# A gated cross-attention layer: context and K/V of two blocks ahead of the first LayerNorm

## What was changed

The context and the K/V weights of blocks 0 and 1 are loaded before x; Wv for the magnitudes is loaded behind the first W1 tiles. K and V of both blocks are projected in the preamble before x is turned, so the slots of block 0 have no K and V left. The largest magnitude of the context is taken at the start of VectorE's program and not with that of Wv, which moves from slot 1 to slot 2, and its unit from slot 2 to slot 3. LN1: ScalarE sums sequences 0, 2 and 4 and VectorE takes 1, 3, 5, 6, 7 (before: ScalarE the odd ones, VectorE the even ones). The order of copies, scales and splits around it is new.

```diff
-        slot_units = {-2: [(0, "K", 0), (0, "K", 1), (0, "M", 0), (0, "V", 0), (0, "V", 1)],
+        slot_units = {-2: [(0, "K", 0), (0, "K", 1), (0, "V", 0), (0, "V", 1), (1, "K", 0), (1, "K", 1),
+                           (1, "V", 0), (1, "V", 1), (0, "M", 0)],
                       -1: [(0, "Q", 0), (1, "M", 0), (0, "Q", 1)]}
...
-            slot_units[s] = [(c, "K", 0), (c, "K", 1)]
+            slot_units[s] = [(c, "K", 0), (c, "K", 1)] if c > 1 else []
...
-            slot_units[s + 3] = [(c, "V", 0), (c, "V", 1)]
+            slot_units[s + 3] = [(c, "V", 0), (c, "V", 1)] if c > 1 else []
...
-        slot_units[2] = [MAX_V] + slot_units[2]
+        slot_units[3] = [MAX_V] + slot_units[3]
...
+            sp.dma_start(ctx_sb[:], ctx_t).then_inc(ctx_in, 16)
+            load_wkv(0)
+            load_wkv(1)
             for b in range(4):
                 sp.dma_start(x_rows[:, b, :], x_tok[b]).then_inc(x_in[b], 16)
             load_wq(0)
-            load_wkv(0)
-            sp.dma_start(ctx_sb[:], ctx_t).then_inc(ctx_in, 16)
             for b in range(4, B):
                 sp.dma_start(x_rows[:, b, :], x_tok[b]).then_inc(x_in[b], 16)
             load_wq(1)
-            load_wkv(1)
-            sp.dma_start(wv_all, wv).then_inc(wv_in, 16)
...
             for n in range(NSTAGE):
                 load_tile(n)
+            sp.dma_start(wv_all, wv).then_inc(wv_in, 16)
...
# ScalarE
-            ln1_sums(1)
-            ln1_sums(3)
+            copy_unit(0, "K", 0)
+            ln1_sums(0)
+            copy_unit(0, "K", 1)
+            ln1_sums(2)
+            copy_unit(1, "K", 0)
             ln1_root(0)
-            copy_unit(0, "K", 0)
-            copy_unit(0, "K", 1)
-            ln1_sums(5)
-            for m in range(4):
+            copy_unit(1, "K", 1)
+            ln1_sums(4)
+            for m in range(3):
                 copy_xn(m)
             split_hi(0)
-            for m in range(4, KC):
+            for m in range(3, KC):
                 copy_xn(m)
-            ln1_sums(7)
             ln1_root(1)
             copy_unit(0, "Q", 0)
-            for m in range(KC, 2 * KC):
+            for m in range(KC, KC + 5):
                 copy_xn(m)
             split_hi(1)
+            for m in range(KC + 5, 2 * KC):
+                copy_xn(m)
...
# VectorE
-            ln1_stats(0)
-            ln1_stats(2)
+            ctx_magnitude()
+            ln1_stats(1)
+            copy_v(0, 0)
+            copy_v(0, 1)
+            ln1_stats(3)
+            ln1_norm(0)
+            ln1_stats(5)
             dve.wait_ge(consts_made, 4)
             largest(0)
-            ln1_norm(0)
-            ln1_stats(4)
+            copy_v(1, 0)
+            copy_v(1, 1)
+            ln1_stats(6)
             scale(0)
             for m in range(3):
                 xn_low(m)
-            ln1_stats(6)
+            ln1_stats(7)
+            split_lo(0)
             for m in range(3, KC):
                 xn_low(m)
-            split_lo(0)
-            copy_v(0, 0)
-            copy_v(0, 1)
             ln1_norm(1)
             largest(1)
-            for m in range(KC, 2 * KC):
+            for m in range(KC, KC + 4):
                 xn_low(m)
             scale(1)
+            for m in range(KC + 4, 2 * KC):
+                xn_low(m)
             split_lo(1)
...
# TensorE
-            project(0, "K", 0)
-            project(0, "K", 1)
-            project(0, "M", 0)
+            for unit in slot_units[-2]:
+                project(*unit)
             turn_x(0)
-            project(0, "V", 0)
-            project(0, "V", 1)
             project(0, "Q", 0)
             turn_x(1)
             project(1, "M", 0)
```

More of the change, by code:

```diff
@@ L575, in ln1_sums @@
             def ln1_sums(b):
+                n = b // 2
                 act.wait_ge(x_in[b], 16)
-                if b > 1:
-                    act.wait_ge(ln1_act, b // 2)
+                if n:
+                    act.wait_ge(ln1_act, n)
                 nc.scalar.activation(scratch, x_rows[:, b, :], ACT.Copy, accum_out=sums[:, 0, b:b + 1])\
                     .then_inc(act_own, 1)
-                act.wait_ge(act_own, b // 2 * 2 + 1)
+                act.wait_ge(act_own, 2 * n + 1)
                 nc.scalar.mul(tiny[:, 7, b:b + 1], sums[:, 0, b:b + 1], -1.0 / H).then_inc(act_own, 1)
-                act.wait_ge(act_own, b // 2 * 2 + 2)
+                act.wait_ge(act_own, 2 * n + 2)
                 nc.scalar.activation(scratch, x_rows[:, b, :], ACT.Square, bias=tiny[:, 7, b:b + 1],
@@ L834, in split_lo, with ctx_magnitude @@
                                                ALU.mult, ALU.subtract).then_inc(w_lo, 1)
+            def ctx_magnitude():
+                dve.wait_ge(ctx_in, 16)
+                link(nc.vector.tensor_reduce(wm[:, NJOB:NJOB + 1], region_c[:], AX.X, ALU.max,
+                                             apply_absolute_value=True))
             def v_magnitudes():
-                dve.wait_ge(ctx_in, 16)
                 dve.wait_ge(wv_in, 16)
-                nc.vector.tensor_reduce(wm[:, NJOB:NJOB + 1], region_c[:], AX.X, ALU.max, apply_absolute_value=True)
                 link(nc.vector.tensor_reduce(wm[:, NJOB + 1:NJOB + 2], wv_all, AX.X, ALU.max,
@@ L867, in ln1_norm @@
                 hs = slice(half * HB, (half + 1) * HB)
[L868 to L872, removed]
+                own, summed = ((slice(1, HB, 2), slice(0, HB, 2)), (slice(HB + 1, B), slice(HB, HB + 1)))[half]
+                nc.vector.tensor_scalar(tiny[:, 7, own], mv[:, own, 0], -1.0, None, ALU.mult)
+                nc.vector.tensor_scalar(tiny[:, 0, own], mv[:, own, 1], LN_EPS, None, ALU.add)
+                dve.wait_ge(ln1_act, 2 + half)
+                nc.vector.tensor_scalar(tiny[:, 0, summed], sums[:, 1, summed], 1.0 / H, LN_EPS, ALU.mult, ALU.add)\
                     .then_inc(ln1_var, 1)
@@ L982, in _ @@
                         copy_v(c, half)
-                if s == 2:
+                if s == 3:
                     attn_scale()
@@ L988, in _ @@
                     largest(job_slot[s])
-                if s == 1:
+                if s == 2:
                     v_magnitudes()
```

## The computation

```python
def layer(x, ctx):                      # x: 8 x 100 x 1024, ctx: 8 x 100 x 256 (first 100 rows of 722)
    q = layernorm(x) @ Wq.T
    k, v = split(ctx @ Wkv.T)
    a = softmax(causal(q k^T / 8)) @ v  # 16 heads
    x = x + tanh(g_xattn) * (a @ Wout.T)
    h = gelu(bitlinear(layernorm(x), W1))          # W1: 4096 x 1024
    return x + tanh(g_ffn) * bitlinear(h, W2)      # W2: 1024 x 4096

def bitlinear(x, w):                    # activations to 8 bits by row, weights to -1, 0, 1
    s = 127 / max(abs(x), axis=-1);  t = 1 / mean(abs(w))
    return (round(x * s) / s) @ (clip(round(w * t), -1, 1) / t).T
```

## Where the time went without the edit

| | |
|---|---|
| median of three runs | 490.61 us (489.98 to 492.72) |
| profiled execution | 490.17 us, span 488.4 us |
| granted TensorE clock, mean | 0.995 |
| TensorE busy | 432.9 us, 89% of the span |
| VectorE / ScalarE / GpSimd busy | 289.2 / 261.7 / 156.0 us |
| HBM | 81.82 MB read, 3.28 MB written, 174 GB/s |

### Its profile

How to read it: one execution, slowest core, us unless ns; L and a number is a source line. 1 busy time by engine, 2 the same in 40 slices (tenths; PEclk the granted TensorE clock), 3 DMA queues, 4 the chain that set the end, 5 groups by cost and what they waited for, 6 DMA issues and landing times.

```text
span 488.4 us, 8053 instructions
## 1 busy us (share of the span) xinstructions
PE 432.9 (89%) x2950; PEld 266.9 (55%) x2950; DVE 289.2 (59%) x600; ACT 261.7 (54%) x584; POOL 156.0 (32%) x144
## 2 busy tenths in 40 slices
PE   0676999997988889879899999999998789999996
PEld 0355575665665657646556665455443356565553
DVE  2587784867879898862222843879787564112211
ACT  3464767767666767865367883677666450000000
POOL 1202021111257777851000002478659650000000
PEclk9998999999999999999999999999999999999999
DMA  7960486887239868679459633549997962200010
GB/s 224 290 252 3 150 284 236 313 280 292 85 132 327 296 210 289 218 238 372 176 172 343 231 117 130 160 148 255 214 206 232 230 126 49 81 34 34 36 53 36
DMA packets 51752, 92.19 MB, mean 189 GB/s; under 512 B 29664, under 2 KB 31712, under 8 KB 51584
## 3 DMA queue, kind: packets, MB, share of 16 engines
q1 hardware_dynamic: 51712, 91.67, 58.8%
HBM read 81.82 MB, written 3.28 MB: 174 GB/s over the span
## 4 chain that ended last, share of the span: by engine, by line
PE 54%; DVE 21%; DMA 7%; ACT 6%; issue 5%; POOL 4%; SPq 2%; ACTq 0%; POOLq 0%; DVEq 0%
PE pair L1186 21%; PE pair L1388 17%; PE pair L1216 4%; PE pair L1351 3%; DMA region_c<-ctx_t 3%; DVE region_w L901 2%; POOL region_i L517 2%; DVE wm L800 2%; PE bank L1266 2%; DVE region_w L833 2%; PE pair L1210 2%; DVE h_part L1066 2%; ACT region_aw L732 2%; POOL region_i L537 2%; DMA stage<-w 2%
## 5 line engine op out<-in xcount | busy, mean ns | idle before, releaser
L1351 PE MATMUL pair<-region_w,region_q 128*128 128x512 fp8e4 (+1 forms) x448 | 88.3, 379 | 1.2 <-ACT region_aw L732 1.1
L517 POOL TENSOR_SCALAR region_i<-stage,wtot 128x1024 int16<-128x1024 f32 x64 | 74.7, 1178 | 46.0 <-DVE region_w L901 26.2
L1186 PE MATMUL pair<-region_x,region_w 128*128 128x400 f16 x384 | 69.0, 333 | 7.2 <-ACT region_h L612 4.8
L553 POOL TENSOR_TENSOR region_q<-region_q,srcp 100x400 f32<-100x400 f32 x32 | 38.1, 1189 | 114.7 <-DVE srcp L963 114.7
L1186 PE MATMUL pair<-region_aw 128*128 128x400 f16 x384 | 66.8, 333 | 3.2 <-DVE region_aw L955 3.2
L1351 PEld LDWEIGHTS pair<-region_w,region_q 128*128 128x128 bf16 (+1 forms) x448 | 38.9, 98 | 46.2 <-ACT region_aw L732 1.8
L1186 PEld LDWEIGHTS pair<-region_x,region_w 128*128 128x128 f16 x384 | 36.6, 98 | 36.4 <-ACT region_h L612 8.4
L1186 PEld LDWEIGHTS pair<-region_aw 128*128 128x128 f16 x384 | 37.1, 98 | 29.8 <-issue 2.1
L631 ACT ACTIVATE region_i<-stage 128x1024 bf16<-128x1024 f32 x45 | 47.7, 1060 | 4.8 <-DMA stage<-w 3.3
L1153 DVE TENSOR_TENSOR region_q<-pair,region_q 128x384 f32<-128x384 f32 (+1 forms) x16 | 9.2, 575 | 62.5 <-PE pair L1388 61.1
L1388 PE MATMUL pair<-region_aw,region_w 128*128 128x416 bf16 x256 | 45.2, 339 | 0.0
(11 more groups left out here) (153 smaller groups left out, 657.4 us busy)
## 6 DMA issues: line engine op xcount, KB each, us to landing
stage<-w SPq DMA_DIRECT2D x120, 512.0 KB, 4.5
region_w<-wq SPq DMA_DIRECT2D x8, 512.0 KB, 4.7
region_w<-wout SPq DMA_DIRECT2D x8, 512.0 KB, 5.5
region_w<-x_tok SPq DMA_DIRECT2D x8, 400.0 KB
region_x<-x_t SPq DMA_DIRECT2D x4, 800.0 KB, 6.4
region_w<-wkv SPq DMA_DIRECT2D x8, 256.0 KB, 4.4
out_t<-region_q SPq DMA_DIRECT2D x8, 208.0 KB, 1.9
out_t<-region_q SPq DMA_DIRECT2D x8, 192.0 KB, 1.9
```

Source lines behind the costliest of these rows:

```text
L517: nc.gpsimd.tensor_scalar(wint[:, int_slot(t), :], stage_tile(n), wtot[:, p // 2, 2:3], 0.0, ALU.mult, ALU.add).then_inc(w_int, 1)
L553: nc.gpsimd.tensor_tensor(sm[:, g % NSM], sm[:, g % NSM], srcp[:, g % 2, :].to_broadcast([S, HB, S]), ALU.mult).then_inc(normed, 1)
L1186: last = nc.tensor.matmul(out, wk[a], xk[b], start=(k == first and n == 0), stop=(k == final and n == 2))
L1351: last = nc.tensor.matmul(out[g * REST:g * REST + w, :], x, w1_q[:, j:j + 4, kk, :], start=(kk == 0), stop=(kk == KC - 1))
```

## Expected

It took TensorE, 93% busy, to bound the slots after an idle start; a gain of 6 us, less 4 us of delay and 0.4 us given back, made -1.6 us: 489.0 us predicted, range 483.5 to 494.0.

## Timing with the edit

Change in run time: +1.0%.

The kernel became slower: 496.47 us, median of four runs (495.72 to 497.86), beside 491.67 us for the kernel before. The ratio is 1.0103, with a 95% interval of 1.0059 to 1.0147. The profiled execution took 496.19 us, its span is 494.3 us, and TensorE's mean granted clock fell from 0.995 to 0.971.

A forecast was written before the change was run, and what follows sets the result against it.

The forecast's parts named there:

- the scale of the second Wq block: In the preamble, now between the low parts of x: estimated to add 1 us.
- the delay of the preamble: Before the slots: 4 us, from the second turning of x 3 us later and the scale of Wq 1 adding 1 us.
- The second turning of x: In the preamble, at 39.67 us before the change: estimated to start 3 us later.
- TensorE's 17 idle us at the start: Start of the preamble: TensorE waits 17.0 us for the context, an idle start into which work from the slots moves.
- Rows of x: In the preamble, behind 1.3 MB of context and K/V weights: first four some 5 us later, about 1 us from the fifth.
- a gain of 6 us in the slots: After 50 us: 6 us counted of 8.1 us leaving the chain, since the maximum overlaps other TensorE work once K is gone.
- 8.1 us of moved work: Leaving the chain after 50 us: K of block 1 2.88 us, V of block 1 3.51, maximum over the context 1.73.
- the moved maximum over the context: Leaving the chain after 50 us: 1.73 us, said to overlap other work of TensorE once K is gone.
- TensorE's high busy share: In the slots of attention: TensorE 93% busy, 18.67 of 20 us in 50 to 70.
- the stream of W1 tiles: Beside the slots: if it paces them up to the mean, TensorE's saving becomes a longer wait for tiles.
- The loads queued behind the split of the second Wq block: Queue held 16.7 us until Wq 1 is split: release 1 to 2 us later, 0.4 us given back.
- The forecast's case on the other side: Slots paced by W1 tiles, later release and most of the 4 us delay staying: 493.5 us; slower had chance 0.27.

## Looking back

### Why the forecast of a small gain was wrong

**The main cause.** The changed kernel is about 1% slower (496.5 us beside 491.7, and 495.3 beside 490.4 when it was run again) because its preamble leaves TensorE with long waits in the middle of its work, at whose end its granted clock stands at 0.50, and because the scale of the second Wq block was put between the parts of x that Q waits for. With the three waits filled by idle products and that scale (with the split that follows it) put back behind, the kernel took 490.35 us beside 490.36 us before: the whole loss of 4.9 us was gone, and the way from the sixth row of x to the first scores was 4.8 us shorter. With the waits filled alone that way was 2.1 us shorter, with the scale put back alone 1.9 us. The filling does not take the waits away, it only keeps the clock up, so part of the loss is the clock and not the waiting.

**The step that failed first: the delay of the preamble, put at 4 us, was 8.1 us** (the first minimum of the scores at 59.4 us for 51.3). It adds up from three pieces of the trace. The second turning of x was forecast 3 us late and came 4.3 us late (43.95 for 39.67 us); GpSimd's rows for it were ready at 42.8 us, 3.4 us later than before, and the rest is the first half of Q 0 at the lower clock. From there to the second half of Q 0 the scale of the second Wq block was priced at 1 us and cost 1.9 (8.05 us for 6.15; with the scale put back alone it was 5.30). And the second half of Q 0 took 6.18 us for 4.22: the forecast had no term for the clock at all, though the trace before already showed it, since the turning of x at 39.67 us, behind a wait of 2.5 us, ran slower (1.32 us for eight products, at a granted clock of 0.50 from 41 to 43 us) than the first (1.54 us for sixteen). The forecast counted TensorE's 17 idle us at the start as free room, and they were; but the room was only moved. Before, TensorE had started at 17 us and in the preamble never again waited over 2.5 us. After, it had done all it could by 21.3 us, and then waited for VectorE three times, 5.9, 4.0 and 4.4 us.

**Why the middle came late.** Rows of x were forecast 5 us late for the first four and about 1 us from the fifth on; ScalarE took the fifth as it came, at 21.6 us for 19.3 (at 18.7 in the profile with the waits filled, so the arrival itself varies). VectorE reads the sixth row next, at 23.9 us, ahead of the peak of the first Wq block, on which the turning of x waits in TensorE's order; from there to the low parts of x it had 1.8 us of work or more in every 2 us. This shows the chain, but the peak ahead of the sixth row, x ahead of the context, or the old sharing of the rows (VectorE takes five now, four before, at 1.5 us a row) was not tried.

**The second step that failed: a gain of 6 us in the slots** out of 8.1 us of moved work. It was 2.4 us at slot 4 and 1.2 at slot 6. Putting K and V of block 1 back made slots 0 to 4 2.7 us longer (21.2 us for 18.5), slots 0 to 6 1.5 us (32.3 for 30.8), and left the kernel as slow (495.9 us), so the moved units are neither the loss nor worth the 6.4 us that their durations sum to. Nor does the moved maximum over the context show by slot 6: with K and V of block 1 back, slots 0 to 6 took 32.3 us, for 32.0 before. Slot 1 did get shorter (4.3 us for 7.7), but slot 2 got longer (6.9 for 5.0): the maximum over Wv, 2.28 us of VectorE, had moved from the one to the other. That move was not tried alone. TensorE's high busy share had stood for a bound of the slots; but with V of block 1 gone TensorE waits 4.3 us in slot 3 for ScalarE's exponentials, and K of block 2 behind that wait takes 3.9 us for about 2.9. The forecast named the stream of W1 tiles as the likeliest taker. A load of it is there, 7.2 us of the chain in slot 2, but with the first four reloaded tiles cut to almost nothing TensorE still waited 3.4 us, and slot 15 came no sooner after slot 0. So neither TensorE's work nor these loads alone hold slots 0 to 4; that the work of VectorE and ScalarE does is argued from their places in the chain and was not tried.

**What held.** The loads queued behind the split of the second Wq block were released later, as forecast, but by 3.8 us (53.4 us for 49.6) and not by 1 to 2. From slot 15 to the end the two profiles differ by less than half a microsecond: the loss is made ahead of slot 0. The forecast's case on the other side, 493.5 us by a stream of W1 tiles that paces the slots, had the direction. Its mechanism is not what made the loss: the delay of 8.1 us was there before the first slot, and the first four reloaded tiles were worth nothing by slot 15. Whether the later tiles pace the later slots stays open.

### What to carry to other kernels

Work moved into an idle start does not shorten a preamble whose end hangs on another engine's chain; it moves TensorE's idle time to the middle, where the next products can pay for it at the lower clock (here 24 products took 5.9 to 7.0 us for 4.22). So give every wait of several microseconds that a new order makes a price for the products behind it, and price what leaves a busy stage by who waits there once it is gone, not by its duration. Idle products in the waits are a cheap test of how much of a loss is clock.

### What the runs showed of the hardware

With the scale of the second Wq block put back alone, a wait of 1.7 us ahead of the second half of Q 0 left that half at 5.90 us, as slow as a wait of 4.4 us did (5.88 to 6.38): the granted clock of that kernel was 0.50 from about 24 to 40 us, 1.00 from 41 to 46, and 0.50 again from 47 to 49.

The granted clock of the rows cannot be read ahead of a change of level: it stands at 1.00 from the start of the kernel after, yet its first eight K products took 5.70 us and the next eight 2.85. The Trainium skill, in "TensorE: Matmul & The Clock Gate" (Part 1: The HAM clock gate), says that the throttled clock is the default and that activity releases it. The durations agree with that, the column of the granted clock does not.

The arrival of the same rows of x, behind the same loads, differed by 2.9 us between profiles (21.2 and 24.1 us for the sixth), while the profiles of one chip were alike (21.2 to 21.3 us in four, 24.1 and 24.4 in two); a difference of half a per cent in one profile of a kernel whose start hangs on loads can be just that.
